# A graph layer's first edge stage: gathers unrolled with indices read in place, six row slots, slots released by TensorE

### What does this kernel compute?

```python
e = jax.nn.relu(ea @ ee_w1 + ee_b1) @ ee_w2 + ee_b2
msg = x[src] + e
agg = jax.ops.segment_sum(msg, dst, num_segments=n)
h = (1.0 + eps) * x + agg
```

### What does the change do?

GpSimd's loop is unrolled over all 196 batches. Each gather reads its indices directly from the loaded index tile, so that VectorE's copies and the small tile go away. The ring has six slots. From the seventh batch on GpSimd waits until the count `rows_free`, raised by TensorE after each batch, shows that the slot's former rows were read; VectorE no longer takes part. The loops of TensorE and VectorE cover six batches a turn, 32 turns and a rest of four.

```diff
-        idx = m.sb("idx", [P, RING, CB], I32)
+        DEEP = 6
+        FULL, REST = divmod(NB, DEEP)
         table = m.sb("table0", [1, 2, NBP + 4], I32)
-        rows = m.sb("rows", [P, RING, CB, 2 * D], F16)
+        rows = m.sb("rows", [P, DEEP, CB, 2 * D], F16)
...
-        idx_ready = [m.sem(f"idx_ready{s}") for s in range(RING)]
-        rows_ready = [m.sem(f"rows_ready{s}") for s in range(RING)]
+        rows_ready = [m.sem(f"rows_ready{s}") for s in range(DEEP)]
...
             pool.memset(eah[ED:ED + 2, :, :], 1.0).then_inc(ones_ready, 1)
-            with pool.Fori(0, NB // RING):
-                for s in range(RING):
-
-                    pool.wait_ge(idx_ready[s], 1)
-                    pool.sem_inc(idx_ready[s], -1)
-                    for k in range(CB):
-                        pool.indirect_dma_start(
-                            rows[:, s, k, :], None, dram["tab0"],
-                            bass.IndirectOffsetOnAxis(ap=idx[:, s, k:k + 1], axis=0),
-                        ).then_inc(rows_ready[s], 16)
+            pool.wait_ge(ld_idx, 16)
+            for b in range(NB):
+                if b >= DEEP:
+                    pool.wait_ge(rows_free, b - DEEP + 1)
+                for k in range(CB):
+                    c = CB * b + k
+                    pool.indirect_dma_start(
+                        rows[:, b % DEEP, k, :], None, dram["tab0"],
+                        bass.IndirectOffsetOnAxis(ap=srcs[:, c:c + 1], axis=0),
+                    ).then_inc(rows_ready[b % DEEP], 16)
...
-            with pe.Fori(0, NB // RING) as i:
-                tiles = tiles_of(nc, PE, table, RING * i, RING)
-                for u in range(RING):
-                    b, s = RING * i + u, u % 2
-                    edge_mlp(1 - s)
-                    lo, end = tiles[u]
-                    pe.wait_ge(hot_ready, 1)
-                    pe.sem_inc(hot_ready, -1)
-                    pe.wait_ge(sum_free, 1)
-                    pe.sem_inc(sum_free, -1)
-                    pe.wait_ge(r_split, 1)
-                    pe.sem_inc(r_split, -1)
-
-                    pe.wait_ge(rows_ready[u], 16 * CB * (i + 1))
-                    sums(sum_ps[:, s, :], s, u, s).then_inc(sum_done, 1)
-                    with pe.If(end > lo + 1):
-                        with pe.Fori(lo + 1, end):
-
-                            pe.wait_ge(xhot_ready, 1)
-                            pe.sem_inc(xhot_ready, -1)
-                            sums(sum_ps[:, 2, :], 2, u, s).then_inc(xsum_done, 1)
-
-                    pe.matmul(used_ps[:], ewa[:, 0:1], ewa[:, 0:1], start=True, stop=True).then_inc(r_free, 1)
-                    pe.matmul(used_ps[:], ewa[:, 0:1], ewa[:, 0:1], start=True, stop=True).then_inc(rows_free, 1)
+
+            def body(tiles, i, u):
+                s = u % 2
+                edge_mlp(1 - s)
+                lo, end = tiles[u]
+                pe.wait_ge(hot_ready, 1)
+                pe.sem_inc(hot_ready, -1)
+                pe.wait_ge(sum_free, 1)
+                pe.sem_inc(sum_free, -1)
+                pe.wait_ge(r_split, 1)
+                pe.sem_inc(r_split, -1)
+
+                pe.wait_ge(rows_ready[u], 16 * CB * (i + 1))
+                sums(sum_ps[:, s, :], s, u, s).then_inc(sum_done, 1)
+                with pe.If(end > lo + 1):
+                    with pe.Fori(lo + 1, end):
+
+                        pe.wait_ge(xhot_ready, 1)
+                        pe.sem_inc(xhot_ready, -1)
+                        sums(sum_ps[:, 2, :], 2, u, s).then_inc(xsum_done, 1)
+
+                pe.matmul(used_ps[:], ewa[:, 0:1], ewa[:, 0:1], start=True, stop=True).then_inc(r_free, 1)
+                pe.matmul(used_ps[:], ewa[:, 0:1], ewa[:, 0:1], start=True, stop=True).then_inc(rows_free, 1)
+
+            with pe.Fori(0, FULL) as i:
+                tiles = tiles_of(nc, PE, table, DEEP * i, DEEP)
+                for u in range(DEEP):
+                    body(tiles, i, u)
+            tiles = tiles_of(nc, PE, table, DEEP * FULL, REST)
+            for u in range(REST):
+                body(tiles, FULL, u)
...
-            def indices(b, s):
-
-                dve.tensor_copy(idx[:, s, :], srcs[:, bass.ds(CB * b, CB)]).then_inc(idx_ready[s], 1)
-
...
-            def advance(b, s, ring, lo, end, following):
+            def advance(b, s, lo, end, following):
...
-                dve.wait_ge(rows_free, 1)
-                dve.sem_inc(rows_free, -1)
-                indices(b - 1 + RING, ring)
-
             dve.wait_ge(ld_dst, 16)
             dve.wait_ge(ld_tab, 16)
-            dve.wait_ge(ld_idx, 16)
-            for b in range(RING):
-                indices(b, b)
             main_hot(0, 0, tiles_of(nc, DVE, table, 0, 1)[0][0])
             dve.wait_ge(chain_sem, 1)
             dve.sem_inc(chain_sem, -1)
@@ -685,20 +678,23 @@
             dve.sem_inc(chain_sem, -1)
             dve.wait_ge(cleared, 1)
             dve.sem_inc(cleared, -1)
-            with dve.Fori(0, NB // RING) as i:
-
-                tiles = tiles_of(nc, DVE, table, RING * i - 1, RING + 2)
-                for u in range(RING):
-                    b, s = RING * i + u, u % 2
-                    if u:
-                        advance(b, s, u - 1, *tiles[u], tiles[u + 2][0])
-                    else:
-                        with dve.If(i > 0):
-                            advance(b, s, RING - 1, *tiles[u], tiles[u + 2][0])
-                        with dve.Else():
-                            low_parts(1 - s)
-                            low_activations(s)
-                            main_hot(b + 1, 1 - s, tiles[u + 2][0])
+
+            def step(tiles, i, u):
+                advance(DEEP * i + u, u % 2, *tiles[u], tiles[u + 2][0])
+
+            with dve.Fori(0, FULL) as i:
+                tiles = tiles_of(nc, DVE, table, DEEP * i - 1, DEEP + 2)
+                with dve.If(i > 0):
+                    step(tiles, i, 0)
+                with dve.Else():
+                    low_parts(1)
+                    low_activations(0)
+                    main_hot(1, 1, tiles[2][0])
+                for u in range(1, DEEP):
+                    step(tiles, i, u)
+            tiles = tiles_of(nc, DVE, table, DEEP * FULL - 1, REST + 2)
+            for u in range(REST):
+                step(tiles, FULL, u)
```

More of the change, by code:

```diff
@@ L619, in add @@
                 dve.tensor_tensor(a, a, sum_ps[:, s, :], ALU.add).then_inc(sum_free, 1)
-            def main_hot(b, row, lo):
-                one_hot16(dve, hot[:, row], iota16, dsts, negbase, b, lo)
             def extra_hot(b, x):
```

### What does the profiler show before the change?

One profiled execution on the slowest core, in us unless ns is written; L12 is line 12 of the kernel. 1 busy time (PEld: TensorE's weight loads), 2 busy tenths in 40 slices (PEclk: granted clock), 3 DMA queues, 4 the chain that ended last, 5 costly groups with the idle time before them and its releaser, 6 DMA issues. The chain is left out here.

```text
span 3754.3 us, 86337 instructions
## 1 busy us (share of the span) xinstructions
PE 2617.0 (70%) x25602; PEld 2279.3 (61%) x25603; DVE 2636.4 (70%) x5897; ACT 1393.3 (37%) x3567; POOL 1654.2 (44%) x1747
## 2 busy tenths in 40 slices
PE   0067777877776778888888888884666777676663
PEld 0056666766665678778788787873555555555552
DVE  3477777777776477777777777765777767777777
ACT  1543444444443455555555565551111111111110
POOL 0177777777776000000000000004667676666664
PEclk9999998899989899999999999995888777878886
DMA  5255555555555000000000000003555555555553
GB/s 161 119 153 150 156 152 153 155 153 151 152 154 142 12 27 21 27 27 21 27 22 26 27 21 27 25 22 107 158 154 155 150 152 151 154 155 153 153 153 113
DMA packets 203582, 393.32 MB, mean 105 GB/s; under 512 B 45287, under 2 KB 98027, under 8 KB 202899
## 3 DMA queue, kind: packets, MB, share of 16 engines
q0 software_dynamic: 75552, 209.66, 20.3%
q1 hardware_dynamic: 125750, 182.11, 15.9%
q10 hardware_dynamic: 2222, 0.87, 0.1%
HBM read 360.28 MB, written 32.20 MB: 105 GB/s over the span
## 5 line engine op out<-in xcount | busy, mean ns | idle before, releaser
L1442 POOL DMA_INDIRECT a_rows<-tab_scratch,a_srcs x784 | 771.3, 984 | 338.0 <-issue 200.7
L522 POOL DMA_INDIRECT rows<-tab_scratch,idx x784 | 768.7, 981 | 244.7 <-issue 221.2
L1507 PE MATMUL sum_ps<-feat,a_hot 128*125 128x264 f32 x1960 | 645.1, 490 | 288.7 <-PEq L1546 234.4
L1507 PEld LDWEIGHTS sum_ps<-feat,a_hot 128*125 128x125 f32 x1960 | 450.3, 239 | 400.7 <-issue 302.8
L925 PE MATMUL z_ps<-ah,w2h 128*128 128x125 f16 x3200 | 607.7, 233 | 0.0
L925 PE MATMUL z_ps<-al,w2h 128*128 128x125 f16 x3200 | 606.2, 230 | 0.0
L925 PE MATMUL z_ps<-ah,w2l 128*128 128x125 f16 x3200 | 604.8, 231 | 0.0
L885 POOL TENSOR_TENSOR hx<-hx,bc_b 125x256 f32<-125x256 f32 x50 | 36.3, 726 | 1227.2 <-POOLq L889 1209.5
L562 PE MATMUL mlp_ps<-ewa,eab 128*128 128x256 f16 x788 | 209.7, 297 | 303.8 <-PEq L558 303.8
L1067 ACT ACTIVATE a<-z,c_be,c_g 128x125 f32<-128x125 f32 x800 | 316.7, 479 | 235.7 <-ACTq L1065 235.7
L1454 ACT ACTIVATE feat<-d 128x32 f32<-128x32 f32 x196 | 45.0, 229 | 952.1 <-ACTq L1453 952.1
(11 more groups left out here) (211 smaller groups left out, 6177.7 us busy)
## 6 DMA issues: line engine op xcount, KB each, us to landing
ea<-edge_t SPq DMA_DIRECT2D x394, 128.0 KB
dstb<-dst_flat SPq DMA_DIRECT2D x196, 256.0 KB, 3.8
rows<-tab_scratch,idx POOLq DMA_INDIRECT x784
a_rows<-tab_scratch,a_srcs POOLq DMA_INDIRECT x784
tab_scratch<-prow SPq DMA_DIRECT2D x50, 128.9 KB
acc<-x SPq DMA_DIRECT2D x5, 1250.0 KB
h_scratch<-h SPq DMA_DIRECT2D x10, 625.0 KB
tab_scratch<-tb SPq DMA_DIRECT2D x10, 625.0 KB
```

What stands on the lines that cost most here:

```text
L522: pool.indirect_dma_start(rows[:, s, k, :], None, dram["tab0"], bass.IndirectOffsetOnAxis(ap=idx[:, s, k:k + 1], axis=0),).then_inc(rows_r ...
L1442: pool.indirect_dma_start(rows[:, b % RING, k, :], None, dram["tab1"], bass.IndirectOffsetOnAxis(ap=srcs[:, c:c + 1], axis=0),).then_inc(r ...
L1507: ins = pe.matmul(out[:], hot[:, h, k, :], feat[:, row, k, :], start=(k == 0), stop=(k == CB - 1))
```

### How long did it take before?

| | |
|---|---|
| time, median of 3 runs | 3755.49 us (3753.58 to 3761.46) |
| time of the profiled execution | 3756.11 us |
| its span in the trace | 3754.3 us |
| busy in the span: PE / DVE / POOL / ACT | 2617.0 (70%) / 2636.4 (70%) / 1654.2 (44%) / 1393.3 (37%) us |
| 784 gathers of the first edge stage (L522) | 768.7 us busy on POOL |
| 784 gathers of the second edge stage (L1442) | 771.3 us busy on POOL |

### Did it help?

Run time went up by 6.2%.

The changed kernel takes 3992.05 us (3981.85 to 3997.29) and the kernel before 3758.31 us; the ratio is 1.062, 95% interval 1.0607 to 1.0634.

A forecast was written before the change was run, and what follows sets the result against it. The prediction took GpSimd's gathers to set the first edge stage's pace, unchanged by unrolling, with only the start on the path: 3755.5 - 4.5 = 3751 us, range 3744 to 3758 (faster 0.17, same 0.74, slower 0.09).

The forecast's parts named there:

- the new loops would leave the pace of 1.285 us per gather as it is: First edge stage: unrolling leaves 1.285 us per gather, since GpSimd waits for nothing but its own issue after the start.
- the second stage untouched: Second edge stage: already has the new form of loop, 984 ns a gather; the sum gives it no change.
- That a gather itself would cost the same: First edge stage, GpSimd: 784 gathers at 981 ns each, 768.7 us; faster beyond 0.2% would need 4 ns off each.
- That GpSimd's wait for released slots would not matter: First edge stage: a deeper ring and slot release without VectorE shorten waits that are not there.
- The forecast of a start 4.5 us earlier: First edge stage's start: GpSimd waits for its own index load alone, so the first gather starts near 192, not 196.65.
- The step from there to the time: First edge stage's end comes as much earlier as its first gather: 3755.5 - 4.5 = 3751 us.
- The strongest rival that I named: First edge stage: GpSimd, waiting on TensorE's releases, is held as in the second; adds about 95 us, 3846 us; slower 0.09.

### Why was the prediction wrong?

**The main cause.** Of the 232 us by which the trace of the changed kernel is longer, 73 us lie in the first edge stage and 152 us in the second, and in both VectorE fetched the instructions of its loop again in every turn. VectorE's loop of the first edge stage grew from four batches and 288 instructions a turn to six and 400, and from then on its instructions were fetched again in every turn: five packets of 8 KB in the instruction queue q14, and 3.6 us from the branch back (the jump from the loop's end to its start) to the next instruction instead of 0.35 us. With VectorE's loop alone put back to four batches (272 instructions from the same start), the first stage ended at 1209.8 us instead of 1282.4, with the ring of six, the unrolled gathers, TensorE's loop of six and its release of slots all kept. Isolated, with 198 never executed instructions that let the second stage run undisturbed, this loop costs about 75 us: 3832.6 us against 3758.

**The larger part lies in a stage that the change doesn't touch.** The longer first-stage code moved the second edge stage's VectorE loop, 395 instructions, by 326 places, and it too was fetched anew in each turn: the branch back rose from 0.32 to 2.97 us and a turn of four batches from 22.68 to 26.00 us, which over its 47 turns is 156 us, near the 152 us that the stage lost. Moving that loop in the kernel before, by instructions that are never executed, gave 3946 us with nothing else changed, and in the changed kernel 198 such instructions ahead of it made 3832.6 us where 186 made 3989.8. With the four-batch loop and a place of the second loop at which it wasn't refetched, everything else of the change cost nothing that could be measured: ratio 1.0006, interval 0.9997 to 1.0016.

The Trainium skill, page Runtime: NRT & Kernel Launch, section Instruction fetch mechanics, says that most engines hold 32 KiB of instructions (512), refilled in 16 KiB blocks, and that a taken branch to a page outside the current window must wait for a DMA fetch. The trace agrees on the stall, with medians of 2.9 to 3.6 us at the branch back. The block it does not show: a packet of the queue that refetched has 8 KB (3.50 MB in 427), and whether two of them make a block no run tells. Both refetched loops, of 400 and 395 instructions, are shorter than those 512, so that length alone doesn't explain them.

**Step by step.** The step that failed is that the new loops would leave the pace of 1.285 us per gather as it is, and the second stage untouched: what a longer loop on VectorE, and the shift of all code behind it, would cost had no term in the sum. The measured pace was 1.368 us per gather (190.97 to 1263.39 us for 784), and the second stage took 1290.3 us instead of 1138.6. That a gather itself would cost the same was right: 981 ns before and after. That GpSimd's wait for released slots would not matter was wrong in its effect, though the wait was a symptom. It came to 76.1 us in the first stage, as the whole group of gathers in the changed kernel shows, and to 5.8 us with VectorE's loop of four batches and the second stage undisturbed:

```profile
L522 POOL DMA_INDIRECT rows<-tab_scratch,srcs x784 | 769.4, 981 | 304.2 <-issue 226.9 <-PE used_ps L602 76.1 <-DMA srcs<-src_cols 1.2
```

The forecast of a start 4.5 us earlier was right in its mechanism: in the changed kernel the first gather starts at 190.97 us instead of 196.65, 5.7 us earlier. The step from there to the time was wrong too, though no more than the forecast 4.5 us hang on it. I had read from GpSimd's gapless gathers that they alone set the pace, so that an earlier start means an earlier end. With both refetches removed the gathers began 6.0 us and ended 3.4 us earlier, TensorE's waits for rows in the stage fell from 34.4 to 5.5 us, and the stage ended at 1210.1 us instead of 1209.7. So the chain of the other engines appears to keep the same pace, and it didn't take up a stall of 3 us a turn. An engine that never waits is a bound, and need not be the only one. What in that chain sets its pace wasn't pursued.

The strongest rival that I named, GpSimd held by late releases as in the second stage, with 3846 us, had the right sign and the wrong cause. The cost of the longer loop shows in VectorE's rows instead: its idle time before it splits the low parts off the edge attributes, with which most batches begin, from 220 to 1190 us, first before and then after the change (total us, times, longest us):

```profile
DVE eab L610 <- DVEq L609: 64.3, 72, 2.6
```

```profile
DVE eab L617 <- DVEq L616: 174.6, 65, 8.5
```

**What stays open.** The two parts don't add up exactly. The first loop alone costs 75 us and the second alone 188 us (in the kernel before, and again with the four-batch loop), together 263 us; the changed kernel lost 234 us. The refetched second stage took 1290 and 1299 us in the two kernels whose first-stage loop was refetched too, and 1321 and 1322 us in the two whose first-stage loop was resident; that is the size of what is missing, and no run explains it. TensorE's lower granted clock there, 0.75 against 0.80, came back with the refetch removed and is a consequence; its share of the loss wasn't measured by itself. Nor is it settled which place exactly keeps a 395-instruction loop resident: with 2152 instructions ahead of it, it was refetched behind the first-stage loop of six batches and resident behind that of four, so the place counted in the built program is not all that decides. The loop of 400 instructions was run at one place only, and may be resident at another.

### What carries over to other kernels?

Look at the instruction queues' packet counts before and after every change of a loop's body: a few packets more a turn meant here that an engine fetched its loop again. Keep the loops of an engine that the critical chain runs through short (here 288 instructions stayed resident, and at 395 the place decided), and unroll an engine's loop only as far as that engine needs it: here the six-slot ring didn't ask for six batches a turn on VectorE. When an untouched stage changes its time, ask whether its code has only moved, and shift it by instructions that never run to find out.

### What did the runs show of the hardware?

- VectorE's loops of 272 and 288 instructions moved no more than a few stray packets in four kernels; the loop of 400 was refetched in three kernels out of three, each time at the same place. The loop of 395 was refetched in four kernels and stayed resident in three, and 12 never executed instructions ahead of it decided it once: 1298.6 us or 1137.1 us for the same stage.
- A refetched turn moved five packets of 8 KB in both stages. The branch back then took 2.8 to 4.5 us in place of 0.29 to 0.37 us.
- TensorE's loop also grew from four batches to six and stayed resident: by its control records in the trace its branch back took 0.27 us (median) before and after. The other instruction queue moved 27 packets instead of 25; that it is TensorE's is inferred from its packet count against TensorE's program.
- VectorE's load of eight tile indices took 0.61 us in one turn of the six-batch loop and 1.86 us in the next, by turns; in the four-batch loop, with six indices, it took 0.81 us.
- GpSimd's code, unrolled over 784 gathers, kept the 0.30 us before each gather and needed no more for a gather (981 ns).
